# Window attention: the projection as two products of 98 columns into one bank, and another order of work within the step

## The diff under test

The projection of a step is done as two products of 98 columns instead of four of 49, and all its output goes to the first bank of `ps_s`. In the loop of TensorE, attend and the norms of slot 0 come ahead of the values. On ScalarE the roots of slot 2 come behind the exponential and the squares and logarithms of slot 0; on VectorE the norms of slot 1 are placed ahead of the denominators; on GpSimd the copies and the offsets stand in another order; and five of the norm pieces move to other slots.

```diff
@@ -415,7 +415,7 @@
         ps_o = pb("ps_o", [P, 512])
         OUT = slice(0, 4 * TOK)
         DENOMINATORS = [16 + r % 16 for r in range(32)]
-        SCORES, PROJ = slice(0, 2 * QH * TOK), slice(2 * QH * TOK, 2 * QH * TOK + TOK)
+        SCORES, PROJ = slice(0, 2 * QH * TOK), slice(2 * QH * TOK, 2 * QH * TOK + PAIR)
         FIRST_HALF, SECOND_HALF = slice(0, HALF), slice(HALF, 2 * HALF)
 
         eps_set = sem("eps_set")
@@ -464,9 +464,7 @@
                     pe.wait_ge(biased, min(s + 4, U))
                     wait(pe, x_ready, s)
                     for i in range(2):
-                        for f in range(2):
-                            x = 2 * i + f
-                            last = nc.tensor.matmul(ps_s[C * i:C * i + C, f, PROJ], wt(b, "pT"), oT[s % 2][:, x * TOK:(x + 1) * TOK], start=True, stop=True)
+                        last = nc.tensor.matmul(ps_s[C * i:C * i + C, 0, PROJ], wt(b, "pT"), oT[s % 2][:, i * PAIR:(i + 1) * PAIR], start=True, stop=True)
                     last.then_inc(p_ps, 1)
 
                 def values(s):
@@ -554,11 +552,11 @@
                 for s in range(FIRST, LAST):
                     if live(s):
                         scores(s)
-                    if live(s - 1):
-                        values(s - 1)
                     if live(s - 2):
                         attend(s - 2)
                     norms(s, 0)
+                    if live(s - 1):
+                        values(s - 1)
                     if live(s - 3):
                         project(s - 3)
                     if live(s - 1):
@@ -628,10 +626,10 @@
                     behind(s - 1, 1)
                     roots(s - 1, 1)
                     behind(s - 1, 2)
-                    roots(s - 1, 2)
                     if live(s - 1):
                         exponential(s - 1)
                     behind(s, 0)
+                    roots(s - 1, 2)
                     if live(s - 2):
                         inverse_denominators(s - 2)
                     roots(s, 0)
@@ -695,7 +693,7 @@
                     dve.wait_ge(p_ps, s + 1)
                     dve.wait_ge(offset_added, 2 * (r + 1))
                     image = X[:, 0:CLS].rearrange("p (f y x) -> p f y x", f=2, x=SIDE)
-                    own = ps_s[:, :, PROJ].rearrange("p f (y x) -> p f y x", x=WS)
+                    own = ps_s[:, 0, PROJ].rearrange("p (f y x) -> p f y x", f=2, x=WS)
                     for y, y0, ny in window_pieces(b, r):
                         for x, x0, nx in column_pieces(b, c):
                             dst = image[:, :, y:y + ny, x:x + nx]
@@ -706,9 +704,9 @@
                     place_norms(s - 1, 0)
                     if live(s):
                         add_bias(s)
+                    place_norms(s - 1, 1)
                     if live(s - 2):
                         spread_denominators(s - 2)
-                    place_norms(s - 1, 1)
                     place_norms(s - 1, 2)
                     if live(s):
                         maxima(s)
@@ -761,14 +759,14 @@
 
                 for s in range(FIRST, LAST):
                     doubles(s - 2, 0)
-                    doubles(s - 2, 1)
                     if live(s + 1):
                         spread_queries_keys(s + 1)
-                    offsets(s - 3, 1)
-                    offsets(s - 1, 0)
+                    doubles(s - 2, 1)
+                    doubles(s - 2, 2)
+                    offsets(s - 1, 1)
                     if live(s):
                         shift(s)
-                    doubles(s - 2, 2)
+                    offsets(s - 1, 0)
 
 
 class NormPlan:
@@ -778,7 +776,7 @@
 
 
     Unit = namedtuple("Unit", "n which row half made")
-    INSIDE = {(1, 0): ((0, 1), (1, 0), (2, 0)), (1, 1): ((3, 0), (4, 0), (5, 0)), (2, 0): ((5, 1), (6, 0), None), (2, 1): ((7, 0), (7, 1), None)}
+    INSIDE = {(1, 0): ((0, 2), (1, 0), (2, 1)), (1, 1): ((3, 1), (4, 0), (5, 0)), (2, 0): ((5, 1), (6, 0), None), (2, 1): ((7, 0), (7, 2), None)}
     AHEAD = {0: ((4, 0), (5, 0), (6, 0)), 1: ((4, 1), (5, 1), (6, 1))}
     BEHIND = {0: ((3, 2), (4, 1), None), 1: ((4, 0), (5, 0), None)}
```

## The computation

```python
h = _layernorm(x, n1g, n1b)                       # rolled by -3 in block 1
xw = _window_partition(h)                         # windows of 49 tokens
q, k, v = qkv of xw, 8 heads of 8 channels
attn = softmax(q * SCALE @ k.T + rpb[rpi] (+ mask), axis=-1)
o = (attn @ v) over the heads -> 64 channels
x = x + _window_reverse(o @ proj_w.T + proj_b)    # the projection
y = _layernorm(x, n2g, n2b)                       # then the MLP
```

## Where the time went without the edit

| | before |
|---|---|
| median of 3 runs (lowest to highest) | 942.14 us (937.36 to 942.64) |
| the profiled execution, its time | 942.19 us |
| the profiled execution, its span | 940.4 us |
| busy in the span: TensorE matmul / weight load | 830.3 us (88%) / 497.2 us (53%) |
| VectorE / ScalarE / GpSimd | 638.7 (68%) / 677.5 (72%) / 507.6 us (54%) |
| L469, projection: matmul, weight load | 57.6 us, 42.2 us, 1024 records each |
| L477 values, L499 attend, L488 transposes, L457 scores: matmul | 87.9, 71.4, 113.3, 119.9 us |

### Profiler output for the unedited kernel

The page is one execution under the profiler, slowest core; times in us unless marked ns, Lnnn a source line. Parts: engine busy times, 40 slices in busy tenths (PEclk is TensorE's granted clock), DMA queues, the critical chain, the costliest instruction groups (busy, mean ns, idle before and its releaser), DMA issues. The chain is left out here.

```text
span 940.4 us, 27969 instructions
## 1 busy us (share of the span) xinstructions
PE 830.3 (88%) x11050; PEld 497.2 (53%) x11050; DVE 638.7 (68%) x1415; ACT 677.5 (72%) x1335; POOL 507.6 (54%) x580
## 2 busy tenths in 40 slices
PE   6789999999998897999999999988986687757996
PEld 2257777777766333677777777663332243323342
DVE  3558888888887112688888888871216999688448
ACT  4567888888887665578888888776655655654667
POOL 4078887788775001788877887754703467200000
PEclk9999999999999798799999999997998898877999
DMA  3000000000000000000000000001000000000003
GB/s 102 1 2 3 3 3 2 3 3 3 3 2 3 1 1 1 2 3 3 3 3 3 3 3 3 2 3 55 1 1 0 0 1 0 0 0 1 1 20 118
DMA packets 4072, 8.67 MB, mean 9 GB/s; under 512 B 834, under 2 KB 3112, under 8 KB 3944
## 3 DMA queue, kind: packets, MB, share of 16 engines
q1 hardware_dynamic: 3944, 6.90, 2.2%
HBM read 3.68 MB, written 3.21 MB: 7 GB/s over the span
## 5 line engine op out<-in xcount | busy, mean ns | idle before, releaser
L755 POOL TENSOR_TENSOR at_prob<-at_prob,at_mx 98x784 f32<-98x784 f32 x128 | 192.4, 1503 | 96.6 <-DVE at_mx L667 95.3
L662 DVE TENSOR_TENSOR at_prob<-at_ps_s,table 98x784 f32<-98x784 f32 x128 | 124.1, 970 | 37.3 <-PE at_ps_s L457 37.2
L457 PE MATMUL at_ps_s<-k_bd,q_bd 64*98 64x196 f32 x1024 | 119.9, 353 | 7.7 <-DVE X L702 4.2
L667 DVE TENSOR_REDUCE at_mx<-at_prob 98x16 f32<-98x784 f32 x128 | 122.5, 957 | 0.1
L577 ACT ACTIVATE at_prob<-at_prob 98x784 f32<-98x784 f32 x128 | 109.1, 852 | 17.9 <-POOL at_prob L755 17.8
L488 PE MATMUL at_ps_t<-common,at_prob 98*98 98x98 f32 x1024 | 113.3, 254 | 6.8 <-ACT at_prob L577 6.8
L582 ACT ACTIVATE at_probT<-at_ps_t 98x784 f32<-98x784 f32 x128 | 104.2, 814 | 7.1 <-PE at_ps_t L488 5.7
L733 POOL TENSOR_TENSOR k_bd<-at_k_sb,common 128x392 f32<-128x392 f32 x128 | 109.2, 853 | 0.0
L488 PEld LDWEIGHTS at_ps_t<-common,at_prob 98*98 98x98 f32 x1024 | 87.6, 128 | 16.3 <-ACT at_prob L577 9.7
L457 PEld LDWEIGHTS at_ps_s<-k_bd,q_bd 64*98 64x98 f32 x1024 | 77.6, 165 | 33.4 <-issue 18.0
L739 POOL TENSOR_SCALAR X<-X,folded_pb 128x392 f32<-128x392 f32 (+2 forms) x34 | 41.1, 1209 | 91.6 <-PE at_ps_t L523 91.6
(11 more groups left out here) (210 smaller groups left out, 1526.4 us busy)
## 6 DMA issues: line engine op xcount, KB each, us to landing
out<-res SPq DMA_DIRECT2D x14, 224.0 KB, 2.0
block_w<-in_blocks SPq DMA_DIRECT2D x2, 485.5 KB, 4.2
pat<-in_patches SPq DMA_DIRECT2D x12, 56.0 KB, 2.8
ew<-in_ew SPq DMA_DIRECT2D x1, 512.0 KB, 4.1
tail_w<-in_tail_w SPq DMA_DIRECT2D x1, 475.5 KB, 3.3
table<-in_biases SPq DMA_DIRECT2D x2, 150.1 KB
ew<-in_ew SPq DMA_DIRECT2D x1, 256.0 KB, 4.2
common<-in_common SPq DMA_DIRECT2D x1, 204.0 KB, 2.9
```

The lines of the kernel that those rows point to most:

```text
L457: last = nc.tensor.matmul(ps_s[0:PAIR, h, f * QH * TOK:(f + 1) * QH * TOK], q_bd[s % 2][r, f, :, :].rearrange("p i q -> p (i q)"), k_bd[s ...
L662: nc.vector.tensor_tensor(prob[s % 2][:], ps_s[0:PAIR, :, SCORES].rearrange("p h (f x) -> p h f x", f=2), own, ALU.add).then_inc(biased, 1)
L667: nc.vector.reduce_max(mx[s % 2][:], prob[s % 2][:].rearrange("p h f (j k) -> p (h f j) k", k=TOK), AX.X).then_inc(max_ready, 1)
L755: nc.gpsimd.tensor_tensor(scored, scored, mx[s % 2][:].unsqueeze(2).to_broadcast([PAIR, 2 * NH, TOK]), ALU.subtract).then_inc(shifted, 1)
```

## Measured

Change in run time: -1.1%.

The changed kernel takes 929.49 us (median, 926.89 to 932.66) beside 941.96 us for the kernel before; the ratio is 0.9887, 95% interval 0.985 to 0.9925. The profiled execution took 926.89 us, its span is 925.1 us. In 18 of the 49, as in the profiled execution of the kernel before (942.19 us, mean granted clock 0.942), it took more than 941 us at a mean granted clock of 0.939 to 0.944, in the others less than 940 us at 0.942 to 0.950.

What follows compares the result with a forecast made beforehand. The prediction took TensorE to bound the attention, busy 270.22 of 290 us. From 942 us it took 9 for the projection and 2 for fewer waits: 931 us, 8 times in 10 between 918 and 943.

Steps and rivals of the forecast that it cites:

- The price of the projection: TensorE's projection, start to the transposes' start: 0.38 us falls to 0.31, 0.07 us x 128 steps = 9 us saved.
- Fewer and longer records: Projection: two products of 98 columns stream as many columns with four weight loads and records in place of eight.
- products in different column groups overlap when they are neighbours: Projection: its halves write different column groups right behind each other and overlap, as attend's records do at under 18 ns.
- what a group gives back shortens the step: Attention on TensorE: groups follow with hardly a gap, so time saved in one shortens each of 128 steps.
- The term for the order: TensorE's waits for exponentials and copies, about 10 us in both blocks: 2 us less on balance under the new order.
- The way to the other side: Attend waits for the copy in three of eight steps, 48 at 0.5 us, 24 us: 957 us; slower by over 1%, chance 0.18.
- the norm pieces behind the transposes: Norm pieces moved behind the transposes give the copy of the probabilities more room in five of eight steps.

Runs made afterwards that it cites:

- the 49: The kernel before, unchanged, timed 49 more times beside the follow-up experiments: median 939.61 us (937.05 to 943.8).

## Looking back

### Why the prediction was right in its sum and wrong in a step

The forecast was 931 us (918 to 943), and 929.49 us was measured. It came as 942 - 9 - 2: 9 us for a cheaper projection, 2 us of fewer waits of TensorE. That the sum was met is luck: 9 us were counted for an edit that gives nothing by itself, and 2 us for one that gives about 6.

**The main cause.** TensorE's new order (the weighted sums, "attend", and the layer-norm pieces of the first slot, "slot 0", ahead of the values) is what makes the kernel faster, and the cheaper projection pays only under it. With the projection changed alone the kernel took 940.20 us beside 939.64 (ratio 1.0003); with all the order and the old projection 933.98 us (0.9933); with the whole change but TensorE's three groups in their old order 943.04 us (1.0027); with the cheaper projection and those three groups moved, nothing else, 932.92 us (0.9938). The whole change gives 0.9887. Under the new order the cheaper projection takes 4.9 us off 116 middle steps, 58 of the 64 of each block; under the old one 0.2 us. A row of eight steps in the middle of a block shows it without the noise of totals: 31.43 us before and with the projection alone, 31.53 with all the order and the old projection, 31.34 with the projection and TensorE's order, 31.18 with the whole change. The last 0.16 us go with the four norm pieces that moved to other slots: with these back in their old slots the row takes 31.35 us.

**The price of the projection: right, its reason half right.** Forecast was 0.31 us from 0.38; measured 0.32, so 0.06 us x 128 = 7.7 us of TensorE's time in place of 9. Two reasons were given. Fewer and longer records is the one that fits: 8 records of 47 ns became 4 of 80. The output also went to one bank in place of two, and no run takes the two apart. That products in different column groups overlap when they are neighbours does not: with four products alternating between the halves, the projection took 0.37 us. The Trainium skill, Perfetto Trace Analysis, section Optimizing Tensor Performance (Matmuls), says that larger matmuls are more efficient than smaller ones where possible; the trace agrees, 80 ns for 98 columns against 94 for twice 49.

**The step that failed: "what a group gives back shortens the step".** This was read from TensorE busy 270.22 of 290 us with hardly a gap. With the projection changed alone, 58 steps of block 0 took 225.3 us, and 225.4 before. The old steps were held by three things. TensorE's list of work was one. The second was a loop through VectorE: scores, bias, a stop until attend had ended, denominators, maxima, residual, and the next scores, which wait for the residual because they share its banks. In a plain step it took 3.62 us and ended 0.14 us behind the residual, exactly when TensorE was free. When the projection gave back 0.06 us, the scores waited 0.07. The third, which held two of eight steps, was ScalarE's list from attend over the norms and the denominators to the copy of the probabilities and the next attend. With the projection alone one step of eight became 0.06 us shorter, and the two behind it 0.03 us longer each, as attend waited for the copy. Putting the denominators behind the maxima shortened the second and lengthened the third, and the kernel took 947.83 us beside 940.74. Attend ahead of the bias's end, and the norms ahead of the values, shorten both: VectorE's wait for scores rose from 12.2 to 36.4 us in 250 us, the shortest steps fell from 3.62 to 3.39 us, and ScalarE's waits for norm products fell from 21.4 to 5.2 us. The scores followed the residual closely in 27 of 57 steps before and in 12 after. The Trainium skill, Perfetto Trace Analysis, section Identifying the Most-Contended Engine, warns that the busy share of matmuls is not a good measure of how close a kernel is to its roofline. No run here measures that distance, but the trace agrees that the share tells little: 270.22 of 290 us busy before, 272.18 after, with shorter steps.

**The term for the order: mis-sized.** 2 us of fewer waits were forecast; with all the order and the old projection the kernel was 5.7 us faster (933.98 beside 939.64 us). The two profiled executions differ by 6.7 us. Of these, 1.4 us lie in the 116 middle steps, and 1.4 us in draining the two pipelines: from the last scores to the last attend 8.0 us in each block, in place of 8.7. Another 3.4 us lie in the first four steps of block 1 (13.9 in place of 17.3 us) and go with the clock: they ran at a mean granted clock of 0.88 in place of 0.66, while block 0's first four took 14.5 and 14.6 us at the same granted clock. The forecast looked neither at the draining nor at the clock. Whether the new order brings the clock back earlier, or it falls differently from one execution to the next, is not shown.

**The way to the other side was real, and smaller.** The forecast named one way to a slower kernel: attend, now earlier, waits 0.5 us for the copy in three of eight steps, 48 in all. In the changed kernel it does wait in 20 of 58 steps, which is three of eight in a full row, but 0.17 us each, 3.4 us in all. What keeps it small was named in part, the norm pieces behind the transposes. The forecast counted five of eight steps with such a piece; three had one before, so two gained it. With the moved pieces back in their old slots, attend waits 5.4 us in 33 steps and the ratio is 0.9932. The larger guard was not named: the norms ahead of the values. With attend alone moved ahead of the values, and the new projection, the wait was 22.8 us in 41 of 58 steps, and the kernel took 975.72 us.

### What to carry to other kernels

An engine without gaps is not yet the bound: where two loops have the same length the second is hidden, and the saving on the first shows up as a wait of the same size (0.06 us saved, 0.07 us waited). Before counting a saving, follow from the next step's first instruction every semaphore that it waits on and see how long before it each was raised; 0.14 us here meant "just in time". In a pipeline over engines that each work in program order, a group's place in the list is a price too: moving it changes when all that stands behind the same wait on the other engines can begin, so move it together with what feeds the engine behind it.

### What the runs showed of the hardware that was not expected

Products of 4-byte operands with 64 output rows cost 47 ns a record at 49 columns and 80 ns at 98, and four of them that alternate between the halves of the output partitions were no faster (0.37 us against 0.38). Attend's 32 records of 49 columns with 32 output rows, spread over four column groups, pass in 0.48 us (205.40 to 205.88 us in the kernel before), 15 ns each.
